# Eight batch iterations written out instead of looped, no front for a ninth batch, and the normalisation of y put first in VectorE's attention step

**Trace summary.** The page is one execution under the profiler, slowest core; times in us unless marked ns, Lnnn a source line. Parts: engine busy times, 40 slices in busy tenths (PEclk is TensorE's granted clock), DMA queues, the critical chain, the costliest instruction groups (busy, mean ns, idle before and its releaser), DMA issues.

```text
span 6879.5 us, 136063 instructions
## 1 busy us (share of the span) xinstructions
PE 6202.6 (90%) x43360; PEld 4010.8 (58%) x43360; DVE 5876.2 (85%) x7137; ACT 4595.0 (67%) x6593; POOL 3153.4 (46%) x1541
## 2 busy tenths in 40 slices
PE   6998999988999889989899899998899988999888
PEld 2674558645585556845567455774557645585554
DVE  0788999799897998979988799888989799897995
ACT  2665768667685677847777467765768567785674
POOL 0104881068601785019830388105871068601883
PEclk9999999999999999999999999999999999999999
DMA  3525894368923688238863398525894368923786
GB/s 142 174 80 162 200 214 130 109 164 198 233 83 140 162 210 212 75 138 181 214 179 93 134 206 205 149 91 163 195 212 130 115 162 199 242 71 135 171 208 165
DMA packets 437437, 1108.91 MB, mean 161 GB/s; under 512 B 50440, under 2 KB 50568, under 8 KB 432480
## 3 DMA queue, kind: packets, MB, share of 16 engines
q1 hardware_dynamic: 256928, 671.49, 30.1%
q0 software_dynamic: 161344, 394.81, 29.1%
q10 hardware_dynamic: 18432, 33.56, 1.3%
HBM read 581.17 MB, written 250.10 MB: 121 GB/s over the span
## 4 chain that ended last, share of the span: by engine, by line
PE 62%; issue 15%; DVE 8%; DMA 6%; POOL 5%; ACT 2%; DVEq 1%; SPq 0%; POOLq 0%; ACTq 0%
PE ps L1286 38%; PE ps L1534 10%; PE ps L1395 7%; POOL area_s L711 5%; PE ps L1336 4%; DMA area_acc<-area_w 2%; DMA z_keep<-z_st 2%; DVE area_s L1095 1%; PE ps L1338 1%; DVE area_h L1207 1%; PE ps L1481 1%; DVE area_u L1105 1%; DVE area_dt L1195 1%; DMA out<-area_acc 1%; DVE area_h L1175 1%
## 5 line engine op out<-in xcount | busy, mean ns | idle before, releaser
L711 POOL TENSOR_TENSOR area_s<-area_u,area_s 128x1024 f32<-128x1024 f32 x1024 | 2546.4, 2580 | 528.5 <-DVE area_u L1198 377.6
L1207 DVE TENSOR_TENSOR_SCAN area_h<-ps,area_s 128x1024 f32<-128x1024 f32 x1024 | 2332.7, 2278 | 56.7 <-POOL area_s L711 52.0
L844 ACT ACTIVATE area_s<-area_s,negmax 128x1024 f32<-128x1024 f32 x1024 | 1178.5, 1151 | 355.5 <-DVE negmax L1095 351.1
L1534 PEld LDWEIGHTS ps<-ident,area_h 128*128 128x128 f32 x8192 | 948.8, 146 | 766.7 <-DVE area_acc L1217 540.7
L1095 DVE CUSTOM_DVE_ANT_0 area_s<-ps,area_dt 128x1024 f32<-128x1024 f32 x1024 | 1242.7, 1214 | 113.2 <-PE ps L1286 112.9
L919 ACT ACTIVATE ps<-area_dt,negA 128x1024 f32<-128x1024 f32 x1024 | 1146.9, 1120 | 260.0 <-DVE area_h L1207 100.9
L1534 PE MATMUL ps<-ident,area_h 128*128 128x128 f32 x8192 | 1145.4, 285 | 182.6 <-DVE area_acc L1217 105.8
L698 POOL TENSOR_TENSOR area_s<-area_s 128x1024 f32<-128x1024 f32 x64 | 176.2, 2753 | 2435.2 <-ACT area_s L888 2435.2
L899 ACT ACTIVATE area_w<-ps,C_nat 128x512 f32<-128x512 f32 x1024 | 703.6, 687 | 658.9 <-PE ps L1534 619.4
L1395 PE MATMUL ps<-ident,area_s 128*128 128x128 f32 x8192 | 1070.7, 274 | 0.0
L1395 PEld LDWEIGHTS ps<-ident,area_s 128*128 128x128 f32 x8192 | 964.9, 142 | 140.4 <-issue 4.2
(11 more groups left out here) (124 smaller groups left out, 5502.1 us busy)
## 6 DMA issues: line engine op xcount, KB each, us to landing
area_acc<-area_w POOLq DMA_DIRECT2D x256, 1024.0 KB, 8.9
area_s<-b_rows SPq DMA_DIRECT2D x256, 512.0 KB, 5.3
q_stack<-qk_keep SPq DMA_DIRECT2D x520, 128.0 KB, 2.7
k_stack<-qk_keep SPq DMA_DIRECT2D x520, 128.0 KB, 3.2
qk_keep<-q_stack SPq DMA_DIRECT2D x144, 256.0 KB, 4.8
qk_keep<-k_stack SPq DMA_DIRECT2D x144, 256.0 KB, 4.8
area_s<-z_keep SPq DMA_DIRECT2D x72, 512.0 KB, 4.5
y_keep<-area_acc POOLq DMA_DIRECT2D x8, 4096.0 KB, 14.6
```

The source lines that it names most:

```text
L711: pool.tensor_tensor(dbu[:, dl % 2, :], U[:, k // (NS * DL) * DL + dl, :], bb[:, q, :], ALU.mult).then_inc(s_dbu.sem, 1)
L844: nc.scalar.activation(S[:, t % SR, :], S[:, t % SR, :], ACT.Exp, scale=-1.0, bias=negmax[:, t % TILES:t % TILES + 1], accum_out=den[:, t ...
L1207: v.tensor_tensor_scan(out=hs[:, q, dl, :], data0=banks(2 * (dl % 2)), data1=dbu[:, dl % 2, :], initial=0.0, op0=ALU.mult, op1=ALU.add).th ...
L1534: last = nc.tensor.transpose(ps[:, 4 + n % 2, dl * P:(dl + 1) * P], hs[:, r % 2, dl, n * P:(n + 1) * P], ident[:, :])
```

**Starting point.**

| | before |
|---|---|
| median of 3 runs | 6893.57 us (6874.33 to 6894.09) |
| the profiled execution | 6881.41 us, span 6879.5 us |
| granted TensorE clock, mean | 0.953 |
| instructions in the span | 136063 |
| PE busy | 6202.6 us (90%) |
| DVE busy | 5876.2 us (85%) |
| ACT busy | 4595.0 us (67%) |
| POOL busy | 3153.4 us (46%) |
| instruction queues q8 and q14 | 6.08 MB and 2.97 MB |

**Computes.**

```python
# x: (8, 1024, 512)
# layer 0
xn = layer_norm(x, norm_w, norm_b)
q, k = heads(xn @ q_w + q_b), heads(xn @ k_w + k_b)
v = heads((xn @ v_w + v_b) * mask)
att = softmax(q @ k.T + (1 - mask) * -1e6)
y = att @ v                                      # what "normalise y" divides by the row sums
h = layer_norm(y, sb_norm_w, sb_norm_b) * (1 + scale) + shift
x = x + silu(h) @ out_w + out_b
# layer 1
xn = layer_norm(x, ln_g, ln_b) * (1 + scale) + shift
x_in, z = split(xn @ in_proj_w.T)
u = silu(causal_conv4(x_in))
dt_r, B, C = split(u @ x_proj_w.T)
dt = softplus(dt_r @ dt_proj_w.T + dt_proj_b)
for t in range(1024):
    h = h * exp(dt[t] * A) + (dt[t] * u[t]) * B[t]
    y[t] = h @ C[t]
out = x + gate * (((y + u * D) * silu(z)) @ out_proj_w.T)
```

**Change tried.** The loop over the batches is a Python loop on all five engines, so its body stands eight times in the program, waits compare with constants, and the no-ops go. Two short inner loops (VectorE's over the states of the first scan half, SP's over the head groups) stay. The last batch no longer loads, normalises, projects, stores or stacks anything for a ninth. In VectorE's attention step the normalisation of y stands ahead of the mask and maximum; the copy of y, the reciprocal and the copy of the transposed tile stay behind it.

```diff
@@ SP
-            with sp.Fori(0, B) as b:
+            for b in range(B):
                 sp.wait_ge(*s_fe.at(b, FRONT))
-                sp.nop(nofuse=True)
...
-                        load_wq_wk()
+                        if b + 1 < B:
+                            load_wq_wk()
...
-                    for u in stores_at(DL * r - 5, DL * r - 1):
+                    for u in stores_at(DL * r - 5, DL * r - 1) if b + 1 < B else ():
                         store_parts(b + 1, u)
                         if u == QK_UNITS // 2 - 1:
                             load_wv(b + 1)
                         if u == QK_UNITS - 1:
                             load_wo(b + 1)
                             parts_stored(b + 1)
-                first_stacks()
+                if b + 1 < B:
+                    first_stacks()
@@ GpSimd
-            with pool.Fori(0, B) as b:
+            for b in range(B):
...
-                load_next(b + 1)
+                if b + 1 < B:
+                    load_next(b + 1)
...
-                load_mask(b + 1)
+                if b + 1 < B:
+                    load_mask(b + 1)
@@ ScalarE
-            with act.Fori(0, B) as b:
+            for b in range(B):
...
-                for hf in range(2):
+                for hf in range(2) if b + 1 < B else ():
                     root(n0, b + 1, hf)
...
-                        if dg and NORM_AT <= r * DL + dl < NORM_AT + NT:
+                        if dg and b + 1 < B and NORM_AT <= r * DL + dl < NORM_AT + NT:
                             normalise_next(b + 1, r * DL + dl - NORM_AT)
                         if dg:
-                            for _, i, low in copies_at(r * DL + dl):
+                            for _, i, low in copies_at(r * DL + dl) if b + 1 < B else ():
                                 copy_unit(b + 1, i, low)
@@ VectorE
-            with dve.Fori(0, B) as b:
+            for b in range(B):
                 dve.wait_ge(*s_mask.at(b, 16))
                 v.tensor_scalar(mask_add, mask_add, -1.0, BIG, ALU.add, ALU.mult).then_inc(s_madd.sem, 1)
                 dve.wait_ge(*s_madd.at(b, 1))
-                dve.nop(nofuse=True)
 
                 for s in range(M_LAG, ALL + Y_LAG):
-                    t = s - M_LAG
-                    if t < ALL:
-                        dve.wait_ge(*s_sc.at(b, t + 1))
-                        if t >= SR:
-                            dve.wait_ge(*s_pt.at(b, 2 * (t - SR + 1)))
-                        dve.nop(nofuse=True)
-                        v.tensor_tensor_reduce(out=S[:, t % SR, :], in0=banks(2 * (t % 2)), in1=mask_add,
-                                               scale=-1.0, scalar=3.0e38, op0=ALU.add, op1=ALU.min,
-                                               accum_out=negmax[:, t % TILES:t % TILES + 1]).then_inc(s_mx.sem, 1)
                     t = s - Y_LAG
                     if t >= 0 and t % HALF == HALF - 1:
                         half = t // HALF
...
                                         ).then_inc(s_yn.sem, 1)
+                    t = s - M_LAG
+                    if t < ALL:
+                        dve.wait_ge(*s_sc.at(b, t + 1))
+                        if t >= SR:
+                            dve.wait_ge(*s_pt.at(b, 2 * (t - SR + 1)))
+                        v.tensor_tensor_reduce(out=S[:, t % SR, :], in0=banks(2 * (t % 2)), in1=mask_add,
+                                               scale=-1.0, scalar=3.0e38, op0=ALU.add, op1=ALU.min,
+                                               accum_out=negmax[:, t % TILES:t % TILES + 1]).then_inc(s_mx.sem, 1)
                     t = s - C_LAG
@@ TensorE
-            with pe.Fori(0, B) as b:
+            for b in range(B):
...
-                            if dg:
+                            if dg and b + 1 < B:
                                 front_step(b + 1, (r - NS) * DL + step)
...
-            pe.wait_ge(*s_fe.at(B, FRONT))
```

More of the change, by code:

```diff
@@ L490, in _ @@
             first_stacks()
-            with sp.Fori(0, B) as b:
+            for b in range(B):
                 sp.wait_ge(*s_fe.at(b, FRONT))
-                sp.nop(nofuse=True)
                 sp.dma_start(wpg_raw, opT.rearrange("(k p) c -> p k c", p=P)).then_inc(s_opl.sem, 16)
-                sp.dma_start(gate_w, gate_rows[bass.ds((b + (B - 1)) & (B - 1), 1), :].rearrange("a t -> (a t)")
+                sp.dma_start(gate_w, gate_rows[columns((b - 1) % B, 1), :].rearrange("a t -> (a t)")
                              .partition_broadcast(P)).then_inc(s_opl.sem, 16)
@@ L528, in _ @@
                 sp.wait_ge(*s_x1.at(b, NT))
-                sp.dma_start(out[bass.ds(b, 1), :, :].rearrange("a (n p) d -> p (a n) d", p=P), X).then_inc(s_x1s.sem, 16)
+                sp.dma_start(out[columns(b, 1), :, :].rearrange("a (n p) d -> p (a n) d", p=P), X).then_inc(s_x1s.sem, 16)
                 sp.dma_start(wz, inT[:, DI:2 * DI].rearrange("(k p) c -> p k c", p=P)).then_inc(s_wz.sem, 16)
@@ L652, in load_next @@
             def load_next(inst):
-                at = inst if isinstance(inst, int) else inst & (B - 1)
+                at = inst % B
                 pool.dma_start(XN, x[columns(at, 1), :, :].rearrange("a (n p) d -> p (a n) d", p=P)).then_inc(s_xn.sem, 16)
             def load_residual(inst):
-                at = inst if isinstance(inst, int) else inst & (B - 1)
+                at = inst % B
                 pool.dma_start(X, x[columns(at, 1), :, :].rearrange("a (n p) d -> p (a n) d", p=P)).then_inc(s_x.sem, 16)
                 pool.dma_start(ob_bc, out_b.partition_broadcast(P)).then_inc(s_ob.sem, 16)
-                after = (inst + 1) & (B - 1)
-                pool.dma_start(X_next, x[columns(after, 1), :, :].rearrange("a (n p) d -> p (a n) d", p=P)
-                               ).then_inc(s_xrow.sem, 16)
+                if inst + 1 < B:
+                    pool.dma_start(X_next, x[columns(inst + 1, 1), :, :].rearrange("a (n p) d -> p (a n) d", p=P)
+                                   ).then_inc(s_xrow.sem, 16)
             def load_mask(inst):
-                at = inst if isinstance(inst, int) else inst & (B - 1)
+                at = inst % B
                 pool.dma_start(mask_add, mask[columns(at, 1), :].rearrange("a t -> (a t)").partition_broadcast(P)
@@ L673, in _ @@
             pool.wait_ge(s_zk.sem, 16)
-            with pool.Fori(0, B) as b:
+            for b in range(B):
                 pool.wait_ge(*s_acc.at(b, 0))
-                pool.nop(nofuse=True)
                 pool.dma_start(y_keep, area_acc[:, :]).then_inc(s_yks.sem, 16)
                 pool.wait_ge(*s_opl.at(b, 32))
-                pool.nop(nofuse=True)
                 for q in range(4):
@@ L715, in add_projected @@
                     pool.wait_ge(*s_ge.at(b, AT["out", 2 * m + 1, 0] + 1))
-                    pool.nop(nofuse=True)
-                    pool.dma_start(out[bass.ds((b + (B - 1)) & (B - 1), 1), 2 * m * P:(2 * m + 2) * P, :]
+                    pool.dma_start(out[columns((b - 1) % B, 1), 2 * m * P:(2 * m + 2) * P, :]
                                    .rearrange("a (n p) d -> p (a n) d", p=P), projected_pair, accum_op=ALU.add
@@ L774, in root @@
                 act.wait_ge(*N.inv.at(b, hf + 1))
-                act.nop(nofuse=True)
                 nc.scalar.activation(rstd[:, rows], rv[:, rows], ACT.Sqrt).then_inc(N.rstd.sem, 1)
@@ L809, in copy_unit @@
                     n = i - FIRST_V
-                    at = 0 if isinstance(inst, int) else (inst & (B - 1)) * NT
+                    at = inst % B * NT
                     nc.scalar.activation(V[:, n, :], ps[:, bank, :], ACT.Identity,
@@ L993, in _ @@
                     scale_by_c(1, NS - 1, n, 1)
-                    for _, i, low in copies_at(NS * DL + n // 2, NS * DL + 12 if n == NT - 1 else None):
+                    for _, i, low in (copies_at(NS * DL + n // 2, NS * DL + 12 if n == NT - 1 else None) if b + 1 < B else ()):
                         copy_unit(b + 1, i, low)
@@ L1150, in _ @@
                         normalise(n2, b, X, 0)
+                    if b + 1 == B:
+                        continue
                     if n == 0:
```

11 lines of the change are left out of this document (removed).

**Estimate beforehand.** It took VectorE and TensorE as nearly level in the attention and VectorE as busy in the last scan half; 79.7 + 47.5 + 14 + 12 = 153 us off 6893.6 gives 6741; predicted 6742 us, 8 times in 10 between 6690 and 6805.

**Outcome.** The kernel now needs 2.5% less time.

| | before | changed |
|---|---|---|
| median | 6890.29 us (6874.33 to 6894.09, 4 runs) | 6711.83 us (6706.38 to 6727.2, 4 runs) |
| ratio, 95% interval | | 0.975 (0.9733 to 0.9767) |
| the profiled execution's span | 6879.5 us | 6709.0 us |
| granted TensorE clock, mean | 0.953 | 0.947 |
| instructions | 136063 | 114578 |

The change takes 178.5 us off by the medians and 170.5 us by the two traces. The prediction was 6742 us.

A forecast was written before the change was run, and what follows sets the result against it.

The forecast's parts named there:

- TensorE's wait for the normalised y: In the attention, TensorE's product with V waits 0.33 us each fourth step; normalising y first recovers 79.7 us in 240 waits.
- That y was ready to be normalised when VectorE's preceding copy ended: Attention: transposed y is in PSUM at 5990.74, the copy ends at 5990.93, so normalisation put first starts right behind it.
- The turn of the loop: At each of seven turns of the batch loop all engines stand about 7 us in issue, TensorE 6.79: 47.5 us.
- 14 us of slow clock: After each turn eight transposes take 1.91 us at about half clock, against 1.03 later; some 2 us a turn.
- The last batch without the work for a ninth: Without the ninth front the last scan half loses little; 12 us taken, together with smaller DMA load in the tail.
- the gain put on the tail: Smaller DMA load in the tail, counted within the 12 us with the last scan half; no size of its own.
- the 67 to 68 of 70 that the forecast read: In the last scan half VectorE is busy 67 to 68 of 70 us, so dropping the ninth front gains little.
- No-ops: The no-ops, removed by the change, were counted as nothing.

**Why the prediction was right, and where its steps missed.**

The changed kernel takes 6711.83 us against 6890.29, ratio 0.975 (0.9733 to 0.9767). The forecast was 6742 us, from four gains of 79.7, 61.5, 12 and 0 us (their sum gives 6740; the 2 us matter to nothing). The largest cause is VectorE's order in the attention: with that alone changed the kernel took 6796.52 us beside 6881.56, 85.0 us less. The second is the loop's turn: only written out it took 6825.71, 55.9 us less. The two together, 140.9 us, are some four fifths of the whole.

**TensorE's wait for the normalised y, forecast at 79.7 us: right, a little small.** Every fourth attention step the product with V waited 0.33 us because VectorE ran a 1.21 us maximum ahead of the 0.29 us normalisation. That y was ready to be normalised when VectorE's preceding copy ended was read from the timeline and held: VectorE waited 2.7 us for the transposed y in the whole span before, and 2.7 us with y first. Two normalisations of y, four steps apart, now start 7.87 us after each other instead of 8.28, 0.41 us less and not 0.33. With TensorE's wait gone VectorE waits less for TensorE as well; its waits ahead of the copy of the transposed tile fell from 162.7 us to 73.7 in the changed kernel. So the two engines had been waiting on each other in turn: TensorE's own work was 61% of the chain of waits in the attention before, and 89% once y comes first. Against this stands a wait that no step of the forecast had: the faster attention reaches the next stack of K sooner, and TensorE waits 6.3 us for its transfer in the changed kernel, 1.3 before.

**The turn of the loop, forecast at 47.5 us of standing still and 14 us of slow clock: right.** The trace of the kernel that is only written out has 47.4 us less between batches and 16.1 us less in the attention; by medians the two bring 55.9 us. The forecast 47.5 is seven times 6.79 us, TensorE's stop at the last turn. That was the shortest of TensorE's seven, which sum to 52.9, while VectorE's sum to 46.9, so that the figure came out to the tenth is luck. That the turn and not the waits on registers makes the stop was argued and is now shown: with two batches to a turn, three stops of 6.4 to 7.1 us are left of seven, and the time falls by 28.8 us. The clock gives the second part. For 9 us after a turn TensorE's granted clock was 0.50 to 0.54, mostly at the lower level of 1.2 GHz, after TensorE had stood for 6.8 to 8.3 us, and eight transposes took 1.91 us where they take 1.04 at 2.4 GHz. From the start of the attention to its first normalised y it took 21.7 to 23.6 us then, and in the written-out kernel 19.9 us at a clock of 1.00 and 20.7 to 21.1 at 0.81. ScalarE's table load at the turn is not what cost the time: at the last turn it ends at 5971.57 us, and the first exponential starts at 5972.83, when VectorE's maximum is there. The Trainium skill, page "Runtime: NRT & Kernel Launch", section "Instruction fetch mechanics", says that instruction prefetch is sequential and that a taken branch with its target outside the current window must first fetch the target. The traces agree with it as far as they go: TensorE, VectorE and ScalarE all stand at the big loop's turn, while the short loop that VectorE keeps in the first scan half costs nothing that shows, as its scans follow each other at 2.84 us at its turns and between them. What the stop consists of, no run here shows.

**The last batch without the work for a ninth, forecast at 12 us: too much, about 5 to 7 us.** The last batch's second scan half falls to 194.9 us, against 201.6 in the kernel before and 199.8 to 202.4 in the written-out kernels that keep that work. What was mis-sized is the gain put on the tail, from lighter DMA traffic: the tail is 92.4 us before and after. By the chain of waits TensorE's products and transposes are 69% of it in both kernels, and two transfers into the accumulator, one after the other, stand at its start. The scan half itself is paced by VectorE, which is busy 188.7 of its 194.9 us (189.3 of 201.5 before; the 67 to 68 of 70 that the forecast read hold for the first 140 us only). TensorE had room there: without the 256 matmuls of the extra work its granted clock over that half is 0.53 where it was 0.93, its groups of eight transposes take 1.97 us where they took 1.04 to 1.09, and the half is still shorter. This half is also why the mean clock of the changed kernel is lower, 0.947 against 0.953. No run left out the extra work alone; this is from the traces only.

**No-ops, forecast at nothing: wrong.** This step of the prediction failed. Taking all 52 out of the written-out kernel gave 21.0 us, putting them back into the changed one cost 15.7 us (6728.66 against 6712.95). A mechanism is seen for a part: a no-op between ScalarE's wait and the square root puts the 1.28 us table load behind the wait, on the path from the attention to the output projection. At the same high clock that stretch is 0.86 us shorter without it, but summed over eight batches it was 0.6, 4.3 and 8.1 us shorter in three comparisons of traces, as TensorE's clock falls at other moments in each execution. Some 6 us more lie in the second scan half, 2 of them in its first eight scans. Why they do, and where the rest is, stays open, and with ranges of 13 and 21 us in the two sets of runs the whole may be less.

Summed from the runs and the traces: 85 + 56 + 16 to 21 + about 5 = 162 to 167 us, against 178.5 us by the first pair of medians, 169.1 us by the second (6882.03 and 6712.95) and 170.5 us by the traces. What is left over is within the spread of the runs. That the forecast came as near as it did is in part luck: the no-ops and the attention gave 21 to 26 us more than it had, the turn (by the medians) and the last batch 11 to 13 us less.

**What to carry to other kernels.**

When two engines are nearly level, look for a short instruction that the other engine waits for and that stands behind a long one which nobody needs yet. Ask whether its own input is there early enough. What reordering gives is then the wait, and somewhat more if the two engines wait on each other in turn; a transfer that was just early enough may then become the next wait. Count the turns of a hardware loop with a large body: here each cost 6.4 to 7.0 us on VectorE and 6.8 to 8.3 on TensorE, and about 2 us more in slow matmuls. If the program may not grow so far, a few batches to a turn bring a part of it back; two to a turn brought 28.8 of 55.9 us. Put nothing between a wait and an activation whose table has to change, so that the load runs during the wait; what this is worth depends on what comes next, and here it was at most a few us in 6700.

**What the runs showed of the hardware that I had not expected.**

- A table load of ScalarE (1.28 us) follows the place of the wait: with a no-op behind the wait 17 loads ended an idle time that VectorE's variance had caused, without it 1 did.
- Written out, the exponential's table is loaded once where it was loaded at the start of each batch (8 loads of 1283 ns before, 4 with two batches to a turn). So the program with the loop loads it anew at each turn, where the written-out one runs without.
- TensorE's granted clock can fall without a stop of TensorE as long as the one at a turn. In the last scan half of the changed kernel, where groups of eight transposes are followed by 0.8 to 1.0 us of idle time, it is 0.53 on average. In five of seven batches it is 0.81 over the first 9 us of the attention.
- The same stretch, from the last normalised y to the output projection, took 13.29 us in five batches and 15.0 to 15.7 in three batches of one execution (written out, without no-ops), with TensorE's granted clock at 0.88 and 0.63. Two executions of the changed kernel differ as well: 13.29 us in two batches of one, 14.42 at best in the other. So single stages of a few us can't be compared from one batch, nor from one trace.
